# Macaron layer with expert feed-forward on one core: up products in three PSUM banks, down products three tiles behind, three banks left for the other steps

## The chip, the core and the metric

The kernel runs on one core of a Trainium2 chip. The metric is the device time of one execution in microseconds (us); lower is better. The core has five engines that run their own instruction streams and meet at semaphores: TensorE (PE; its weight loads are PEld), VectorE (DVE), ScalarE (ACT), GpSimd (POOL) and SyncE (SP), which here only issues DMAs. A name with a q (SPq, ACTq, POOLq) is that engine's instruction sequencer issuing a DMA. Matrix products land in PSUM, which the program uses as eight banks of 128 x 512 float32.

## The reference, cut to what matters

4096 tokens of width 128 go through a feed-forward layer of 12 experts, a gated recurrent mixer, and the same feed-forward again:

```python
x = x + 0.5 * ffn(layernorm(x))      # x: (8, 512, 128)
x = x + mixer(layernorm(x))
x = x + 0.5 * ffn(layernorm(x))

def ffn(x):                          # E = 12 experts, K = 3 chosen, H = 512
    logits = x @ Wg
    topw, sel = top_k(logits, 3);  topw = softmax(topw)
    h = gelu(x @ Wup[e] + bup[e])    # 128 -> 512, exact GELU
    y = h @ Wdown[e] + bdown[e]      # 512 -> 128
    return sum over the 3 chosen e of topw * y

def mixer(x):                        # per sequence of 512 tokens
    u = silu(x @ Wg + bg) * (x @ Wi + bi)
    y = Cp * (Bp * A^t convolved with u along t) + Dp * u
    y = layernorm(y) * gamma + beta
    y = silu(y @ Wfg + bfg) * (y @ Wfu + bfu) @ Wfd + bfd
    return y @ Wo + bo
```

## The kernel before

**Tiles and phases.** The tokens are split into two halves h = 0 and 1 of 2048. Only the three chosen experts of a token are computed: the rows of one half are sorted by expert into 59 tiles of 128 rows (NTL = 59, in 15 groups of up to four, NG = 15). There are four phases n = 0 to 3: first feed-forward of half 0 and of half 1, then second feed-forward of half 0 and of half 1, so 236 tiles i = 59 n + k (list TILES). All engines walk the same list of slots i, each in its own order.

**One tile.** TensorE's up(i) (L863-L877) makes 4 products of 128x128 into one PSUM bank HB[i % 2] (banks 0 and 1); ScalarE's gelu(i) (L1028-L1038) turns them into hT[i % 3]; down(i) (L879-L887) accumulates four products into a bank YB[i % 2] (banks 2 and 3); VectorE's bias_down(i) (L1562-L1569) adds the bias into Ys. The float32 products run as two passes, so a tile's up counts as 8 matmul records in the trace, and its down as 8. In slot i TensorE does up(i), then the downs that the function downs(i) names, then the transpose of the next group of rows (turn_x, L837-L846), then side steps:

```python
for i in range(NI):
    ...
    up(i)
    for n, j in firsts(i)[1]:
        turn_first(n, j)
    for x in downs(i):
        down(x)
    if next_group(i) is not None:
        turn_x(next_group(i))
    for step in SLOTS["P"][i]:
        side(step)
```

Before the change downs(i) is tile i - 2. VectorE does bias_down of the same tile at the head of its slot i, and its own side steps after it.

**Side steps.** The table CHAIN places the mixer and the routing of the next feed-forward into the slots of phases 1 and 2, one column for each quarter q = 0 to 3 of a half. In order: G0/G2 add the gathered expert outputs to X (VectorE, L1121, L1139), S1 norm, G scale (ACT L944), A1 transpose, A2 two products of 512 columns (banks drained by ACT L968/L969 and VectorE L1220), C1 to C3 the recurrence, A3 transpose, S3 norm, A4 transpose, A5 two products, U5 (L1242, L1244), A7 product, added to X by VectorE (L1248), T transpose of X, N norm and scale (ACT L958), L routing logits (PE L767, read by VectorE from L1169 on), K counts (PE L793-L797), from which VectorE writes the scatter positions SX (L1211).

**Banks of the other steps.** Banks 4 to 7 are handed out by the function ring(): each step takes the bank that by the slot table comes free first, and its first write waits for the semaphore that tells that the previous user of this bank was read (bank() and drained()).

**GpSimd** (L644-L690) moves rows by indirect DMA: gather_x (L651) fetches the tiles of phase 0; scatter_x (L664) writes the normalised rows of one half, sorted by expert, to HBM, 48 DMAs a half; gather_y (L677) fetches a half's 48 blocks of expert outputs back; scatter_y (L686) writes the outputs of phase 3. Between the DMAs of phases 0 to 2 stands a memset of 0.33 us (L644) as a pause. Its order is fixed: 59 gathers and 48 scatters for half 1 (phase 0), then 48 gathers and 48 scatters for each of phases 1 and 2, then 48 gathers and 59 scatters mixed. The first scatter of a quarter waits for ACT's N and for SX; the first gather_y waits until the phase's last groups of Ys are stored.

**Turn of a phase.** SyncE loads the first rows of the new phase (load_rows, L505) once three quarters are scattered; TensorE meets them in slot k = 58, where turn_first stands between up(i) and the down. SyncE stores a finished group of Ys in slots with k % 4 == 2 (store_y, L534). The last group of a phase is stored by ScalarE in two parts (L1059), behind gelu of k = 0 and k = 1 of the next phase; the second part waits for bias_down of the last tile.

## Time and profile before

| | us |
|---|---|
| median of 3 runs | 695.61 (695.18 to 696.0) |
| the profiled execution | 694.77 |
| its span, first to last instruction | 693.0 |
| PE busy | 582.4 (84%) |
| POOL busy | 515.7 (74%) |
| ACT busy | 418.9 (60%) |
| DVE busy | 350.6 (51%) |
| mean granted TensorE clock | 0.926 |

The span is what the trace covers; 1.8 us of the profiled execution lie around it. Busy shares are averages over the whole span. An instruction that only waits or issues a DMA is not counted as busy, so the gap between two indirect DMAs on POOL appears as "idle before". In brackets behind a row stands the idle time of that engine just before it and the instruction that ended it.

### The profile page before, as it was taken

The page shows a single profiled execution, that of the slowest core. Times are in us where ns is not written, and L with a number is a line of the kernel's source. Part 1 is how long each engine was busy: PE and PEld are TensorE (multiplying, and loading weights), DVE is VectorE, ACT ScalarE, POOL GpSimd, SP SyncE. Part 2 cuts the span into 40 slices and gives each one's busy share as a digit, 9 for nine tenths or more (in the row PEclk, how much of TensorE's full clock was granted, in tenths as well). Part 3 has the DMA queues.
Part 4 walks back from the last instruction along what each step waited for, and adds up shares of the span by engine and source line. Part 5 has one row for each costly group of instructions (what it writes and reads, how often), then busy time and mean ns, then how long its engine had stood idle before and what let it go on. Part 6 is the DMA issues. An engine that isn't in the chain of part 4 may idle for free. (4 is left out here: it accounts for less than half of the span.)

```text
span 693.0 us, 17992 instructions
## 1 busy us (share of the span) xinstructions
PE 582.4 (84%) x4591; PEld 544.2 (79%) x4591; DVE 350.6 (51%) x1636; ACT 418.9 (60%) x1280; POOL 515.7 (74%) x731
## 2 busy tenths in 40 slices
PE   8379999888599898899958888989995989999604
PEld 7269999888599788688958777878895989999501
DVE  5954463541014576787704748798660622323206
ACT  2546776554266786587627568768772856666313
POOL 1168888888888887058888888607888877777773
PEclk9769999999799999899989999999997999999956
DMA  8575767586497665356638875634655888776136
GB/s 222 191 182 164 211 186 207 163 221 178 124 262 222 199 192 165 83 145 181 186 100 255 224 240 170 177 98 144 202 175 141 239 259 252 231 213 194 50 129 200
DMA packets 121845, 127.88 MB, mean 185 GB/s; under 512 B 17178, under 2 KB 84561, under 8 KB 121749
## 3 DMA queue, kind: packets, MB, share of 16 engines
q1 hardware_dynamic: 106452, 99.52, 49.1%
q0 software_dynamic: 12992, 26.11, 13.6%
q10 hardware_dynamic: 2304, 1.11, 0.6%
q8 instruction: 42, 0.69, 0.5%
q14 instruction: 55, 0.44, 0.2%
HBM read 96.62 MB, written 30.79 MB: 184 GB/s over the span
## 5 line engine op out<-in xcount | busy, mean ns | idle before, releaser
L1036 ACT ACTIVATE hT<-ps,BU 128x128 f32<-128x128 f32 x944 | 269.0, 371 | 129.8 <-PE ps L872 127.8
L872 PE MATMUL ps<-xT,WU 128*128 128x128 f32 x1888 | 261.2, 283 | 12.6 <-DMA WU<-in_L_ffn_Wup_dram 7.5
L885 PE MATMUL ps<-WD,hT 128*128 x1888 | 259.2, 282 | 12.9 <-DVE Ys L1568 11.8
L872 PEld LDWEIGHTS ps<-xT,WU 128*128 128x128 f32 x1888 | 239.4, 198 | 24.5 <-issue 15.1
L885 PEld LDWEIGHTS ps<-WD,hT 128*128 128x128 f32 x1888 | 238.0, 198 | 16.2 <-issue 16.2
L664 POOL DMA_INDIRECT xs<-XN,SX x144 | 144.3, 1002 | 75.3 <-issue 47.8
L1568 DVE TENSOR_TENSOR Ys<-ps,BD 128x128 f32<-128x128 f32 x236 | 67.5, 289 | 227.8 <-PE ps L885 223.4
L677 POOL DMA_INDIRECT YG<-ys,SY x144 | 150.2, 1043 | 30.3 <-issue 29.4
L644 POOL MEMSET breath<- 128x256 f32 x299 | 98.7, 330 | 0.2
L651 POOL DMA_INDIRECT xl<-xn,SG x59 | 60.0, 1017 | 22.2 <-DVE SG L1505 12.7
L686 POOL DMA_INDIRECT yk<-Ys,row x59 | 59.0, 1000 | 18.1 <-issue 14.7
L1139 DVE SCALAR_TENSOR_TENSOR X<-YG,WK,X 128x128 f32<-128x128 f32 x96 | 26.6, 346 | 31.0 <-DMA YG<-ys,SY 30.9
L1013 ACT ACTIVATE xT<-ps 128x512 f32<-128x512 f32 (+1 forms) x55 | 32.6, 593 | 11.8 <-PE ps L842 8.1
L842 PE MATMUL ps<-ident,xl 128*128 128x128 f32 x216 | 33.0, 275 | 6.1 <-DMA xl<-xn,SG 6.1
L1026 ACT ACTIVATE xT<-ps 128x128 f32<-128x128 f32 x20 | 5.6, 281 | 46.6 <-PE ps L853 46.0
L1121 DVE SCALAR_TENSOR_TENSOR X<-YG,WK,X 128x128 f32<-128x128 f32 x48 | 16.9, 352 | 32.8 <-DMA YG<-ys,SY 31.4
L842 PEld LDWEIGHTS ps<-ident,xl 128*128 128x128 f32 x216 | 25.4, 142 | 6.8 <-issue 6.8
L918 PE MATMUL ps<-WD,ident 128*128 128x512 f32 x12 | 7.9, 813 | 22.8 <-ACT WD L1072 22.8
L853 PE MATMUL ps<-ident,xl 128*128 128x128 f32 x20 | 6.5, 337 | 23.6 <-DMA xl<-xs 22.4
L918 PEld LDWEIGHTS ps<-WD,ident 128*128 128x128 f32 x12 | 2.9, 255 | 27.2 <-ACT WD L1072 24.8
L853 PEld LDWEIGHTS ps<-ident,xl 128*128 128x128 f32 x20 | 3.4, 168 | 24.3 <-issue 24.3
L1072 ACT ACTIVATE WD<-WD,WK 128x128 f32<-128x128 f32 x24 | 7.2, 387 | 24.6 <-DMA WD<-yk 24.6
(256 smaller groups left out, 594.4 us busy)
## 6 DMA issues: line engine op xcount, KB each, us to landing
WU<-in_L_ffn_Wup_dram SPq DMA_DIRECT2D x236, 256.0 KB
ys<-Ys SPq DMA_DIRECT2D x42, 256.0 KB, 2.9
xl<-xs SPq DMA_DIRECT2D x118, 66.0 KB, 2.0
xl<-xs SPq DMA_DIRECT2D x59, 64.0 KB, 1.8
WD<-in_L_ffn_Wdown_dram SPq DMA_DIRECT2D x12, 256.0 KB, 5.3
WD<-yk SPq DMA_DIRECT2D x4, 768.0 KB, 7.1
xs<-XN,SX POOLq DMA_INDIRECT x144
YG<-ys,SY POOLq DMA_INDIRECT x144, 3.5
```

Source lines behind the costliest of these rows:

```text
L644: po.on(e.memset(breath[:], 0.0))
L651: e.indirect_dma_start(xl[m % NXL][:, k % 4, 0:D], None, xn0, bass.IndirectOffsetOnAxis(SG[:, k:k + 1], 0), bounds_check=x_top, oob_is_err ...
L664: e.indirect_dma_start(xs[h], bass.IndirectOffsetOnAxis(SX[h][:, k, t:t + 1], 0), XN[h][:, t, :], None, bounds_check=row_top, oob_is_err=F ...
L677: e.indirect_dma_start(YG[:, t, k, :], None, ys[h], bass.IndirectOffsetOnAxis(SY[h][:, q, k, t % 4:t % 4 + 1], 0), bounds_check=y_top, oob ...
L686: e.indirect_dma_start(yk, bass.IndirectOffsetOnAxis(row[g % NROW][:, k % 4:k % 4 + 1], 0), Ys[(3 * NG + g) % NYS][:, k % 4, :], None, bou ...
L842: i = e.transpose(ps[:, j * P:(j + 1) * P], xl[m % NXL][:, j, 0:D], ident[:])
L872: x = e.matmul(HB[i % 2][:, c * P:(c + 1) * P], WU[i % NW][:, c * P:(c + 1) * P], xT[m % 2][:, j * P:(j + 1) * P], start=True, stop=True)
L885: x = e.matmul(YB[i % 2][:, 0:D], hT[i % 3][:, c * P:(c + 1) * P], WDf[:, bass.ds(r + c * P, P)], start=(c == 0), stop=(c == C - 1))
L1013: e.activation(xT[m % 2][:, 0:w], psum[USED[("X", m, 0, 0)][0][0]][:, 0:w], ACT.Copy).then_inc(s_xh, 1)
L1036: x = e.activation(hT[i % 3][:, c * P:(c + 1) * P], HB[i % 2][:, c * P:(c + 1) * P], ACT.Gelu, bias=BU[:, bass.ds(b + c, 1)])
L1139: i = e.scalar_tensor_tensor(x, YG[:, j, k, :], WK[h][:, j, k:k + 1], x, ALU.mult, ALU.add)
L1568: e.tensor_tensor(Ys[m % NYS][:, k % 4, :], YB[i % 2][:, 0:D], BD[:, bass.ds(bd_at.pop((m, k % 4)), D)], ALU.add).then_inc(s_Y, 1)
```

## The change

Up products take three banks (HB = banks 0 to 2, up(i) waits for gelu(i - 3)); down products and bias_down run three tiles behind, still in two banks (YB = banks 3 and 4); there are four hT buffers; the other steps have banks 5 to 7, handed out anew by ring(), with another reading time for step A3. SyncE stores a group one slot later (k % 4 == 3, and k = 58), and ScalarE stores the two parts of the last group behind gelu of k = 1 and k = 2.

```diff
@@ -37,6 +37,11 @@
 NXL = 3
 NYS = 6
 NROW = 7
+LAG = 3
+NHB = 3
+NHT = 4
+BANK = NHB + 2
+NSIDE = 8 - BANK
 RSQRT_SEED = float(0x5F3759DF)
 
 R2, R1, R0 = 0.375145406, -3.335914569, 5.001549558
@@ -145,12 +150,12 @@
 
 
 
-READ = {("A2", 1): 2, ("A3", 0): 3, ("A5", 1): 2}
+READ = {("A2", 1): 2, ("A3", 0): 3.5, ("A5", 1): 2}
 
 
 def downs(i):
 
-    return [i - 2, i - 1, i] if i == NI - 1 else [i - 2] if i >= 2 else []
+    return list(range(i - LAG, NI)) if i == NI - 1 else [i - LAG] if i >= LAG else []
 
 
 def next_group(i):
@@ -199,13 +204,13 @@
 def ring():
 
     used, last = {}, {}
-    free, now, n = [0] * 4, -1, 0
+    free, now, n = [0] * NSIDE, -1, 0
 
     def take(step, count):
         nonlocal n
         for u in range(count):
-            b = min(range(4), key=lambda x: (free[x], (x - n) % 4))
-            used.setdefault(step, []).append((4 + b, last.get(b)))
+            b = min(range(NSIDE), key=lambda x: (free[x], (x - n) % NSIDE))
+            used.setdefault(step, []).append((BANK + b, last.get(b)))
             last[b] = (step, u)
             free[b] = now + READ.get((step[0], u), 1)
             n = b + 1
@@ -246,7 +251,7 @@
             return ctx.enter_context(nc.semaphore(name))
 
         psum = [ctx.enter_context(nc.psum_tensor(f"ps{i}", [P, 512], F32)) for i in range(8)]
-        HB, YB = psum[0:2], psum[2:4]
+        HB, YB = psum[0:NHB], psum[NHB:NHB + 2]
 
         xs = [nc.dram_tensor(f"xs{h}", [ROWS, DX[h]], F32, kind="Internal").ap() for h in range(NH)]
         xn0 = nc.dram_tensor("xn0", [1 + NT * P, D], F32, kind="Internal").ap()
@@ -334,7 +339,7 @@
 
         xl = [sb(f"xl{i}", [P, 4, DX[1]]) for i in range(NXL)]
         xT = [sb(f"xT{i}", [P, 512]) for i in range(2)]
-        hT = [sb(f"hT{i}", [P, HID]) for i in range(3)]
+        hT = [sb(f"hT{i}", [P, HID]) for i in range(NHT)]
         Ys = [sb(f"Ys{i}", [P, 4, D]) for i in range(NYS)]
         eq, dk = sb("eq", [P, 4, 2]), sb("dk", [P, 4])
         row = [sb(f"row{i}", [P, 4], U32) for i in range(NROW)]
@@ -561,7 +566,7 @@
                 if i + 4 < NI:
                     load_w(i + 4)
 
-                if n < 3 and k % 4 == 2 and k >= 4:
+                if n < 3 and k >= 4 and (k % 4 == 3 or k == NTL - 1):
                     store_y(m - 1)
                 if n + 1 < NPH and k in (NTL - 3, NTL - 2):
                     load_rows(NG * (n + 1) + k - (NTL - 3))
@@ -866,10 +871,10 @@
                 m, j = NG * n + k // 4, k % 4
                 e.wait_ge(s_w[i % NW], 16 * (i // NW + 1))
                 e.wait_ge(*((s_xh, m - n - 1) if k >= singles(n) else (s_xh0, single(n, k) + 1)))
-                if i >= 2:
-                    e.wait_ge(s_h, i - 1)
+                if i >= NHB:
+                    e.wait_ge(s_h, i - NHB + 1)
                 for c in range(C):
-                    x = e.matmul(HB[i % 2][:, c * P:(c + 1) * P], WU[i % NW][:, c * P:(c + 1) * P],
+                    x = e.matmul(HB[i % NHB][:, c * P:(c + 1) * P], WU[i % NW][:, c * P:(c + 1) * P],
                                  xT[m % 2][:, j * P:(j + 1) * P], start=True, stop=True)
                 x.then_inc(s_up, 1)
 
@@ -882,7 +887,7 @@
                 if i >= 2:
                     e.wait_ge(s_Y, i - 1)
                 for c in range(C):
-                    x = e.matmul(YB[i % 2][:, 0:D], hT[i % 3][:, c * P:(c + 1) * P], WDf[:, bass.ds(r + c * P, P)],
+                    x = e.matmul(YB[i % 2][:, 0:D], hT[i % NHT][:, c * P:(c + 1) * P], WDf[:, bass.ds(r + c * P, P)],
                                  start=(c == 0), stop=(c == C - 1))
                 x.then_inc(s_dn, 1)
 
@@ -911,11 +916,11 @@
             for x, q in enumerate((0, 2)):
                 g = NQ + q
                 e.wait_ge(*drained(LAST[x]))
-                e.matmul(psum[4 + x][:], ident[:], X[:, 4 * g:4 * g + 4, :].rearrange("p t d -> p (t d)"),
+                e.matmul(psum[BANK + x][:], ident[:], X[:, 4 * g:4 * g + 4, :].rearrange("p t d -> p (t d)"),
                          start=True, stop=False)
                 for k in range(K):
                     e.wait_ge(s_fs, K * x + k + 1)
-                    i = e.matmul(psum[4 + x][:].rearrange("p (t d) -> p t d", d=D), ident[:], YL[:, 4 * q:4 * q + 4, k, :],
+                    i = e.matmul(psum[BANK + x][:].rearrange("p (t d) -> p t d", d=D), ident[:], YL[:, 4 * q:4 * q + 4, k, :],
                                  start=False, stop=(k == K - 1))
                 i.then_inc(s_fp, 1)
 
@@ -1030,10 +1035,10 @@
                 n, h, k = TILES[i]
                 b = b_at.pop((NG * n + k // 4, k % 4))
                 e.wait_ge(s_up, i + 1)
-                if i >= 3:
-                    e.wait_ge(s_dn, i - 2)
+                if i >= NHT:
+                    e.wait_ge(s_dn, i - NHT + 1)
                 for c in range(C):
-                    x = e.activation(hT[i % 3][:, c * P:(c + 1) * P], HB[i % 2][:, c * P:(c + 1) * P], ACT.Gelu,
+                    x = e.activation(hT[i % NHT][:, c * P:(c + 1) * P], HB[i % NHB][:, c * P:(c + 1) * P], ACT.Gelu,
                                      bias=BU[:, bass.ds(b + c, 1)])
                 x.then_inc(s_h, 1)
 
@@ -1051,11 +1056,11 @@
                 if k == NTL - 1 and n + 1 < NPH:
                     turn_first(n + 1, 0)
                 gelu(i)
-                if k < 2 and n:
+                if 1 <= k < 3 and n:
 
                     m = NG * n - 1
-                    a, b = (0, size(NG - 1) - 1) if k == 0 else (size(NG - 1) - 1, size(NG - 1))
-                    e.wait_ge(s_Y, NTL * n - 1 + k)
+                    a, b = (0, size(NG - 1) - 1) if k == 1 else (size(NG - 1) - 1, size(NG - 1))
+                    e.wait_ge(s_Y, NTL * n - 2 + k)
                     e.dma_start(ys[(n - 1) % 2].rearrange("(j p) d -> p j d", p=P)[:, 4 * (NG - 1) + a:4 * (NG - 1) + b, :],
                                 Ys[m % NYS][:, a:b, :]).then_inc(s_ys[m % NYS], 16)
                 if next_group(i) is not None:
@@ -1074,7 +1079,7 @@
             for x, q in enumerate((0, 2)):
                 g = NQ + q
                 e.wait_ge(s_fp, x + 1)
-                e.activation(X[:, 4 * g:4 * g + 4, :].rearrange("p t d -> p (t d)"), psum[4 + x][:], ACT.Copy
+                e.activation(X[:, 4 * g:4 * g + 4, :].rearrange("p t d -> p (t d)"), psum[BANK + x][:], ACT.Copy
                              ).then_inc(s_fe, 1)
 
         @block.vector
```

The instructions of TensorE in slot k = 36 of phase 2, just ahead of the first scatter of half 1. Names: ps is a PSUM bank, xl the rows of the next group, eW2 the table of experts, wgc the routing weights, sT0 the transposed X of quarter 0, s_u5 the semaphore of U5, s_X that of the addition L1248, s_xh that of the evacuated transposes. Before:

```order
L842 MATMUL ps7<-ident,xl1 128x128 [waits s_xl1,s_e1]
L842 MATMUL ps7<-ident,xl1 128x128 x3
L438 TENSOR_LOAD eW2 [waits s_tab]
L767 MATMUL ps4<-wgc,sT0 128x12 [waits s_u5,s_wc,s_te]
L767 MATMUL ps4<-wgc,sT0 128x12 x3
L741 MATMUL ps6<-ident,X 128x128 [waits s_X]
L741 MATMUL ps6<-ident,X 128x128 x3
L872 MATMUL ps1<-xT1,WU5 128x128 [waits s_h,s_xh,s_w5]
```

The same place after the change:

```order
L847 MATMUL ps5<-ident,xl1 128x128 [waits s_xl1,s_e1]
L847 MATMUL ps5<-ident,xl1 128x128 x3
L443 TENSOR_LOAD eW2 [waits s_tab]
L772 MATMUL ps6<-wgc,sT0 128x12 [waits s_X,s_wc,s_te]
L772 MATMUL ps6<-wgc,sT0 128x12 x3
L746 MATMUL ps5<-ident,X 128x128 [waits s_xh,s_X]
L746 MATMUL ps5<-ident,X 128x128 x3
L877 MATMUL ps2<-xT1,WU5 128x128 [waits s_h,s_xh,s_w5]
```

The order is the same; the logits of quarter 0 now lie in the bank that A7 of quarter 1 used, so they wait for s_X, which the next transpose waited for already.

The instructions of ScalarE at the start of phase 1, from the gelu of k = 0 to the evacuation of the second group (ys0 is the stored output, xT the transposed rows, taba the table of the first groups). Before:

```order
L1036 ACTIVATE hT2<-ps1,BU 128x128
L1059 DMA ys0<-Ys2 128x2x128 [waits s_Y]
L1026 ACTIVATE xT1<-ps5 128x128 [waits s_xp0]
...
L1036 ACTIVATE hT0<-ps0,BU 128x128
L1059 DMA ys0<-Ys2 128x128 [waits s_Y]
L1026 ACTIVATE xT1<-ps6 128x128 [waits s_xp]
...
L1036 ACTIVATE hT1<-ps1,BU 128x128
```

The same place after the change:

```order
L1041 ACTIVATE hT3<-ps2,BU 128x128
L1031 ACTIVATE xT1<-ps5 128x128 [waits s_xp0]
...
L1041 ACTIVATE hT0<-ps0,BU 128x128
L1064 DMA ys0<-Ys2 128x2x128 [waits s_Y]
L1031 ACTIVATE xT1<-ps6 128x128 [waits s_xp]
...
L1041 ACTIVATE hT1<-ps1,BU 128x128
L1064 DMA ys0<-Ys2 128x128 [waits s_Y]
L443 TENSOR_LOAD eB1 [waits s_taba]
L1018 ACTIVATE xT0<-ps7 128x512 [waits s_up,s_xp]
```

Both stores have moved behind the gelu of the next tile; the second now stands between the gelu of k = 2 and the evacuation of the second group.

## Rows read from the trace of the kernel before

**Rows 1.** The page, costliest groups: GpSimd's scatters and gathers; busy, mean | idle before.

```profile
L664 POOL DMA_INDIRECT xs<-XN,SX x144 | 144.3, 1002 | 75.3 <-issue 47.8
L677 POOL DMA_INDIRECT YG<-ys,SY x144 | 150.2, 1043 | 30.3 <-issue 29.4
```

**Rows 2.** The waits, GpSimd's: us in total, times, longest.

```profile
POOL xs L664 <- issue: 47.8, 143, 24.2
...
POOL xs L664 <- ACT XN L958: 27.5, 1, 27.5
```

**Rows 3.** The timeline of GpSimd at its restarts: start us, us, what.

```profile
200.59 1.04 POOL L677 DMA_INDIRECT YG<-ys,SY  x1 [0.16 <-issue]
...
301.36 1.03 POOL L664 DMA_INDIRECT xs<-XN,SX  x1 [27.51 <-ACT XN L958]
...
372.68 1.04 POOL L677 DMA_INDIRECT YG<-ys,SY  x1 [0.16 <-issue]
...
470.62 1.03 POOL L664 DMA_INDIRECT xs<-XN,SX  x1 [24.19 <-issue]
...
542.56 1.04 POOL L677 DMA_INDIRECT YG<-ys,SY  x1 [0.16 <-issue]
...
682.96 1.02 POOL L677 DMA_INDIRECT YG<-ys,SY  x1 [0.30 <-issue]
```

**Rows 4.** The timeline, phase 3: the twentieth bias_down (first of the x2) and its scatter.

```profile
579.57 0.70 DVE L1568 TENSOR_TENSOR Ys<-ps,BD 128x128 f32<-128x128 f32 x2
...
587.75 0.99 POOL L686 DMA_INDIRECT yk<-Ys,row  x1 [0.31 <-issue]
```

**Rows 5.** The timeline, phase 2, slots k = 30 to 36.

```profile
448.11 1.67 DVE L1139 SCALAR_TENSOR_TENSOR X<-YG,WK,X 128x128 f32<-128x128 f32 x6 [3.57 <-DMA YG<-ys,SY]
...
452.91 1.19 PE L885 MATMUL ps<-WD,hT 128*128 x8 [2.60 <-DVE Ys L1568]
...
464.19 0.68 DVE L1248 TENSOR_TENSOR X<-X,ps 128x512 f32<-128x512 f32 x1
...
464.48 0.96 PE L767 MATMUL ps<-wgc,sT 128*128 128x12 f32 x8
...
465.47 0.41 DVE L1169 MAX8 V<-ps 128x8 f32<-128x12 f32 x4 [0.41 <-PE ps L767]
...
467.83 0.20 PE L793 MATMUL ps<-M,LT 128*128 128x48 bf16 x1
```

**Rows 6.** Windows: busy PE, PEld, DVE, ACT, POOL (x), clock, DMA share.

```profile
448.11:464.87 16.76, 13.63 (x106) 11.91 (x105) 15.58 (x71) 10.15 (x30) 0.00 (x0) 1.00 0.43 126
275.90:301.40 25.50, 22.04 (x147) 19.15 (x146) 20.26 (x98) 15.90 (x45) 0.04 (x1) 0.87 0.30 79
```

**Rows 7.** The timeline, phase 1, slots k = 31 to 38.

```profile
275.95 1.67 DVE L1139 SCALAR_TENSOR_TENSOR X<-YG,WK,X 128x128 f32<-128x128 f32 x6 [3.95 <-DMA YG<-ys,SY]
...
285.17 1.12 PE L741 MATMUL ps<-ident,sT 128*128 128x128 f32 x4 [3.24 <-DVE sT L1230]
```

**Rows 8.** The timeline of ScalarE after each turn: the second store, at the first also its gelu.

```profile
194.45 0.37 ACTq L1059 DMA_DIRECT2D ys<-Ys  x1
195.20 1.14 ACT L1036 ACTIVATE hT<-ps,BU 128x128 f32<-128x128 f32 x4
...
365.66 0.34 ACTq L1059 DMA_DIRECT2D ys<-Ys  x1
...
536.23 0.34 ACTq L1059 DMA_DIRECT2D ys<-Ys  x1
```

**Rows 9.** ScalarE's DMA queue (q10) from 198.6 to 199.1 us: packets, MB, share.

```profile
q10 hardware_dynamic: 8, 0.00, 2.2%
```

**Rows 10.** The same queue from 539.6 to 540.0 us.

```profile
q10 hardware_dynamic: 5, 0.00, 1.8%
```

**Rows 11.** The tile view of ys, DMAs that read or write it.

```profile
DMA to landing us min/median/max: 2.2/3.3/5.6
```

**Rows 12.** The waits, TensorE's own for a gelu.

```profile
PE ps L872 <- ACT hT L1036: 2.1, 3, 1.0
```

## Prediction

> **What bounds the kernel now.** The page comes first, and it misleads if it is read by busy shares: TensorE is busy 84% of the span and GpSimd 74%, so the change seems to touch the bound engine. The second look is at what GpSimd's 26% are. Its indirect DMAs are issued one behind the other, and the time between two is counted as idle: 30.3 us before 144 gathers is 0.21 us each, and of the 75.3 us before the scatters 27.5 and 24.2 are single waits, which leaves 23.6 us over 142, or 0.17 us each [rows 1, 2]. From its first gather of expert outputs at 200.59 to its last one at 682.96 GpSimd therefore stops twice only, for 27.51 us until 301.36 and for 24.19 us until 470.62; at 372.68 and 542.56 it passes from scatters to gathers with its usual pause of 0.16 us [rows 3]. So the time is made of stretches in which GpSimd works through a fixed list, and of two links between them. I call them link A (phase 1, slots k = 31 to 38) and link B (phase 2, k = 30 to 37): GpSimd has fetched the last expert output of a half, VectorE adds it to X, and GpSimd can go on only when TensorE, ScalarE and VectorE have walked on to the slot in which quarter 0 is scattered.
>
> Third, is GpSimd really on its own in phase 3, where its scatters need bias_down? I paired the n-th scatter with the n-th bias_down of that phase. The tightest of the 59 pairs is the twentieth: bias_down ends at 579.57 + 0.29 = 579.86 (half of the row of two), the scatter starts at 587.75, so there are 7.9 us to spare [rows 4]. The chain of waits on the page leads through TensorE in this phase, but TensorE has slack there.
>
> Fourth, who is late inside the links. Both begin with VectorE idle for the gathered rows (3.95 us before 275.95, 3.57 us before 448.11): whatever TensorE gains or loses ahead of them, up to those 3.6 us, is given back there [rows 5, 7]. In link B VectorE is busy 15.58 of 16.76 us up to 464.87, the end of the addition that closes A7 of quarter 1 (464.19 + 0.68) [rows 5, 6]. In link A TensorE waits 3.24 us for VectorE's recurrence before 285.17, and the granted clock of the stretch is 0.87, a mix of the full 2.4 GHz and the halved 1.2 GHz, against 1.00 in link B [rows 6, 7].
>
> **The change, part by part.**
>
> *Down products three tiles behind, third HB bank, fourth hT buffer.* No instruction is added. up(i) may now start one gelu earlier, down(i) has one tile more of room behind gelu. What this can save is what TensorE loses to a late gelu: 2.1 us in 3 waits over the whole kernel, none in a link [rows 12]. YB keeps two banks, and VectorE's bias_down has moved back by the same one slot as the down, so a down in slot i still needs the bias_down of VectorE's slot i - 2. The wait of 2.60 us at 452.91 stays: there down(149) waited for tile 147 in slot 151, and now down(148) waits for tile 146 in the same slot [rows 5]. Each slot between the first and the last still holds one up and one down, so the turns of the phases keep their length; the missing down at the start comes back in slot 235, which runs four. Saved on the path: 0. In phase 3 bias_down comes one slot (about 2 us) later against 7.9 us of room [rows 4]: 0.
>
> *Three banks for the other steps.* The question for each step is whether the new predecessor in its bank had been read, by the trace of before, when the step wrote. Nearly all have room. One step of link B has not: the logits of quarter 0 start at 464.48, and now they take the bank of A7 of quarter 1, which VectorE has read only at 464.87 [rows 5]. The hand-over between the two engines is short (the logits end at 464.48 + 0.96 = 465.44, and VectorE starts on them at 465.47); I allow 0.05 to 0.25 us. The logits start at 464.92 to 465.12, 0.44 to 0.64 us late, and everything behind them is one chain: VectorE waits for them already (0.41 us before 465.47), then TensorE's counts at 467.83 wait for VectorE, then SX, then the scatter at 470.62. Earlier it can't come, since VectorE is busy without a break up to the addition. Cost: +0.5 us. In link A no wait ahead of the scatter is lengthened; one step behind its counts waits about 0.2 us, where GpSimd runs again: 0.
>
> *Stores of the last group one slot later.* This is the move that reaches GpSimd, since gather_y waits for these rows in HBM. At the first turn the second store was issued at 194.45; now it stands behind the gelu of k = 2, which ends at 195.20 + 1.14 = 196.34, 1.9 us later [rows 8]. Its last packets ran up to 199.1 [rows 9], 4.6 us after the issue; GpSimd was free at 200.59 - 0.16 = 200.43 [rows 3]. With 4.6 us the data are there at 200.9, 0.5 us late; at the third turn the same transfer took 3.8 us (536.23 to 540.0) [rows 8, 10], and with that they come at 200.1, in time. I take +0.3. Second turn: 365.66 + 1.9 + 4.6 = 372.2 against 372.52: 0. Third: 536.23 + 1.9 + 3.8 = 541.9 against 542.40: 0, at most 0.3 with 4.6. The slowest landing of a DMA on this tensor is 5.6 us [rows 11]; with that the three are late by 1.5, 0.6 and 1.3 us, which is the upper end. On ScalarE the evacuation of the next rows stands behind the store, about 0.4 us later, in a ramp that ends in GpSimd's slack: 0. SyncE's stores move one slot, and nothing on its queue behind them is on the path: the rows for the turn are requested before.
>
> The Trainium skill ("DMA: Bandwidth & Descriptors", Anatomy of one DMA) gives a fixed cost of about 2.0 us and little more for 64 KB. By that the first store would land at about 198.5, and this term would be nothing; the trace does not agree (4.6 and 3.8 us with other transfers in the queues), and the sum goes by the trace.
>
> **Sum.** 0 + 0.5 + 0.3 = +0.8 us. Against the profiled execution's 694.77 this gives 695.6; the median of the runs stands 0.84 us above that execution, so the median should be 695.61 + 0.8 = **696.4 us**. Bounds of the same case: nothing at the stores and 0.44 in link B gives 696.05; 0.64 + 0.5 + 0.3 + 0.2 for small bank waits gives 697.2. About 0.2% (1.4 us) is what a measurement of this kernel can tell from no change.
>
> **Rivals.**
>
> *Faster: TensorE's holes count after all.* If the extra tile of room takes TensorE's waits for gelu (2.1 us) and shortens the 2.60 us hole of link B, up to 4.7 us go and 0.8 come: 691.7; with half of it, 694.1. For it: TensorE is the busiest engine, 84%. Against it: the hole is ended by VectorE through a bank pair that the change leaves at two, and only 3 waits are gelu's. Chance 0.10.
> The Trainium skill ("Perfetto Trace Analysis", Optimization Strategy) reads a gap that repeats on the engine that should be saturated as a possible sign that buffers in PSUM are too few, which speaks for this rival. The rows above name GpSimd as the saturated engine, and its two gaps are no buffer's.
>
> *Slower: the late stores hold GpSimd at the turns.* Place: the first gather of each of the phases 1 to 3. It decides once the second store needs more than 4.1 us (200.43 - 196.34) at the first turn. At 5.6 us in all three it costs 3.4 us, with link B 3.9: 699.5; at 5.2 us in the first and third, 1.1 + 0.9 + 0.2 + 0.5 = 2.7: 698.3. For it: the weight loads are issued at the same time and the queues are full. Against it: the two landings shown took 4.6 and 3.8. Chance 0.12.
>
> *Slower: TensorE's clock falls in link B too.* Link A's wait of 3.24 us lies in a stretch at 0.87; the 2.60 us of link B left it at 1.00 [rows 6, 7]. Link A lost (1 - 0.87) x 25.5 = 3.3 us of full-speed time; the same in link B would make the logits late by up to 3.3 us beyond VectorE's end: 699.7. The wait itself does not grow, so I give 0.05. The clock in link A could equally stay up (at most 3.3 us won), which I count in the faster chance, 0.02.
>
> **How the numbers follow.** The forecast has 0.71, of which 0.05 lies above 697.0 by its own bounds and the spread of the runs (0.4 us each way). Slower by over 0.2%: 0.05 + 0.12 + 0.05 = 0.22; faster: 0.10 + 0.02, less 0.02 for a gain too small to tell = 0.10; within 0.2%: 0.68. The range leaves out the far ends of the rivals: 694.6 to 698.6.
>
> **What would show it.** Right: GpSimd stops twice again, for about 27.5 and 24.7 us; the first gathers of phases 1 to 3 follow the last scatter by 0.2 to 0.7 us; the logits of link B start right at the end of VectorE's addition. The bank term is wrong if the logits still start ahead of it, the store term if the gather at the first turn waits over 1 us or not at all. The whole is wrong if GpSimd has other waits, or if a link is over 2 us shorter or longer.

## The result, and the profile after

The changed kernel takes 700.19 us (median of 10 runs, 697.88 to 702.64) against 695.07 (10 runs, 692.43 to 696.08): ratio 1.0078, 95% interval 1.0058 to 1.0097, slower by 5.1 us. The prediction was 696.4 with a range up to 698.6: outside its range. Its profiled execution took 697.25 us (span 695.2, mean clock 0.916), less than every one of the ten others, so this one profile shows only part of the loss; two more profiles of the same kernel stand in the table and with the experiments.

GpSimd's work is what it was. The page's costliest groups, busy, mean | idle before (compare [rows 1]):

```profile
L669 POOL DMA_INDIRECT xs<-XN,SX x144 | 144.4, 1003 | 77.2 <-issue 48.6
L682 POOL DMA_INDIRECT YG<-ys,SY x144 | 149.0, 1035 | 31.8 <-issue 30.8
```

Scatters and gathers last the same; the idle time ahead of the scatters is 1.9 us longer, of the gathers 1.5 us. Its waits (compare [rows 2]):

```profile
POOL xs L669 <- issue: 48.6, 143, 25.0
...
POOL xs L669 <- ACT XN L963: 28.7, 1, 28.7
...
POOL YG L682 <- DMA ys<-Ys: 1.0, 1, 1.0
```

and its timeline at the restarts, in order of time, with the idle time before in brackets (compare [rows 3]):

```profile
201.49 1.05 POOL L682 DMA_INDIRECT YG<-ys,SY  x1 [1.03 <-DMA ys<-Ys]
...
302.89 1.03 POOL L669 DMA_INDIRECT xs<-XN,SX  x1 [28.65 <-ACT XN L963]
...
374.36 1.04 POOL L682 DMA_INDIRECT YG<-ys,SY  x1 [0.33 <-issue]
...
471.96 1.03 POOL L669 DMA_INDIRECT xs<-XN,SX  x1 [24.98 <-issue]
...
544.40 1.05 POOL L682 DMA_INDIRECT YG<-ys,SY  x1 [0.63 <-issue]
...
685.20 1.00 POOL L682 DMA_INDIRECT YG<-ys,SY  x1 [0.30 <-issue]
```

A line that did not exist before stands there: GpSimd waits for a DMA that writes ys, at the first turn. The usual pause before such a gather is 0.16 us, so the three turns waited 0.87, 0.17 and 0.47 us, and the two long waits are 1.1 and 0.8 us longer. The bracket at the first turn, 1.03 us, is over the 1 us that the prediction had set as the sign that its store term is wrong.

Link B with its timeline (compare [rows 5]) and both links as windows, busy PE, PEld, DVE, ACT, POOL (x), clock, DMA share, from VectorE's last sums to GpSimd's restart:

```profile
448.35 0.88 DVE L1144 SCALAR_TENSOR_TENSOR X<-YG,WK,X 128x128 f32<-128x128 f32 x3 [1.78 <-DMA YG<-ys,SY]
...
462.04 0.16 DVE L1118 SCALAR_TENSOR_TENSOR na<-mv,nr 128x4 f32<-128x4 f32 x1
462.57 0.29 DVE L1573 TENSOR_TENSOR Ys<-ps,BD 128x128 f32<-128x128 f32 x1 [0.36 <-issue]
...
464.92 0.68 DVE L1253 TENSOR_TENSOR X<-X,ps 128x512 f32<-128x512 f32 x1
465.52 0.28 DVE L1573 TENSOR_TENSOR Ys<-ps,BD 128x128 f32<-128x128 f32 x1
466.82 0.33 DVE L1174 MAX8 V<-ps 128x8 f32<-128x12 f32 x3 [1.01 <-PE ps L772]
```

```profile
465.75 1.03 PE L772 MATMUL ps<-wgc,sT 128*128 128x12 f32 x8 [0.79 <-DVE X L1253]
```

```profile
277.18:302.89 25.71, 19.22 (x125) 17.19 (x124) 20.23 (x97) 13.35 (x39) 0.00 (x0) 0.80 0.25 73
448.36:471.97 23.61, 21.17 (x155) 17.64 (x154) 20.70 (x105) 17.71 (x48) 0.01 (x1) 1.00 0.43 126
```

The reader is to see two things. The logits now start 0.15 us after the addition's end at 465.60, and wait 0.79 us for it; before they ran beside it. And the addition itself starts 16.56 us into the link (464.92 - 448.36), where it was 16.08 [rows 5]: VectorE has lost 0.36 us in an idle spot ahead of a bias_down that before followed without a break.

**A ledger for all runs.** In the table and the texts below a turn's wait is the first gather's start less that of the last scatter, less 1.47 us, the value at all three turns of the kernel before. The landing is the time from the last gather of a half to VectorE's sums that use it. A link runs from there to GpSimd's restart. By rounding the last digit can differ by one from the rows shown. Each experiment's ratio is to runs of the kernel before that were timed with it (medians 694.94 us for e1 to e4, 693.84 for e5, e6, e8 and e9, 694.45 for e7, 694.39 for f1 to f3).

| us | turns 1, 2, 3 | landing, link A | clock A | landing, link B | clock B | profiled |
|---|---|---|---|---|---|---|
| before | 0, 0, 0 | 3.43, 25.41 | 0.87 | 3.01, 22.51 | 1.00 | 694.77 |
| after | 0.87, 0.17, 0.47 | 4.28, 25.71 | 0.80 | 2.70, 23.61 | 1.00 | 697.25 |
| a2_look (same kernel) | 1.87, 0.67, 0.94 | 4.04, 25.89 | 0.80 | 2.71, 23.59 | 1.00 | 699.11 |
| a3_look (same kernel) | 2.95, 0.66, 0.71 | 3.24, 26.00 | 0.80 | 3.32, 23.61 | 1.00 | 700.27 |
| e1_banks | 0, 0, 0.28 | 3.30, 25.66 | 0.87 | 3.01, 23.11 | 1.00 | 695.04 |
| e2_lag | 2.90, 0.18, 0.52 | 4.04, 25.29 | 0.80 | 3.46, 23.52 | 0.93 | 701.10 |
| e3_late_store | 1.11, 0, 1.34 | 3.25, 25.57 | 0.80 | 3.12, 22.51 | 1.00 | 696.61 |
| e4_early_store | 1.32, 0, 0 | 4.28, 25.98 | 0.80 | 3.37, 23.59 | 1.00 | 698.85 |
| e5_lag_early | 0, 0, 0.32 | 3.68, 25.61 | 0.80 | 2.69, 22.58 | 1.00 | 693.09 |
| e5b_look (same kernel) | 0.92, 0, 0 | 4.21, 26.03 | 0.80 | 2.78, 22.59 | 1.00 | 695.83 |
| e6_sp_store | 1.31, 0, 0 | 3.56, 25.42 | 0.80 | 3.45, 23.40 | 0.93 | 697.45 |
| e7_one_bank | 0, 0, 0 | 3.74, 25.67 | 0.87 | 3.01, 23.12 | 1.00 | 695.53 |
| e8_early_wait | 0.47, 0, 0 | 4.06, 25.50 | 0.80 | 2.66, 23.22 | 1.00 | 695.11 |
| e9_store_two_late | 2.21, 0.58, 2.17 | 3.23, 25.20 | 0.86 | 3.46, 22.50 | 1.00 | 699.56 |
| f1_earlier_store | 0, 0, 0 | 3.30, 24.50 | 0.93 | 3.77, 23.43 | 0.93 | 694.96 |
| f2_sp_later | 0.66, 0, 0 | 2.73, 25.92 | 0.87 | 3.56, 23.51 | 0.93 | 696.83 |
| f3_changed_mended | 0.61, 0, 0 | 4.09, 25.06 | 0.86 | 2.62, 23.60 | 1.00 | 696.90 |

### The profile page after: what moved, and what is told of

The parts are those of the page before. It is cut to its first block and busy times, and to the rows that moved or that the text cites. A ratio compares the mean times of both kernels' runs of the same rounds, so it can differ in the third digit from the quotient of the medians.

```text
span 695.2 us, 17990 instructions
## 1 busy us (share of the span) xinstructions
PE 584.3 (84%) x4591; PEld 546.4 (79%) x4591; DVE 351.0 (50%) x1636; ACT 417.9 (60%) x1280; POOL 514.5 (74%) x731
## 3 DMA queue, kind: packets, MB, share of 16 engines
q10 hardware_dynamic: 2304, 1.11, 0.6%
## 5 line engine op out<-in xcount | busy, mean ns | idle before, releaser
L923 PEld LDWEIGHTS ps<-WD,ident 128*128 128x128 f32 x12 | 2.9, 255 | 25.2 <-ACT WD L1077 23.1
L1077 ACT ACTIVATE WD<-WD,WK 128x128 f32<-128x128 f32 x24 | 7.2, 387 | 23.6 <-DMA WD<-yk 23.6
```

## The experiments

The edits are cut to the lines that matter: where ScalarE's stores change their slot, the part of the group and the semaphore value that they wait for move with it.

**e1_banks**: three HB banks, four hT buffers and three banks for the other steps, but the lag and the stores of before (against the changed kernel).

```diff
-LAG = 3
+LAG = 2
-                if n < 3 and k >= 4 and (k % 4 == 3 or k == NTL - 1):
+                if n < 3 and k % 4 == 2 and k >= 4:
-                if 1 <= k < 3 and n:
+                if k < 2 and n:
```

> Three up banks, four hT buffers and three banks for the other steps, but downs two tiles behind and all stores where they were before. The whole change cost 5.4 us (0.78%). Theory S (the stores of the last group come too late for GpSimd's first gather of a phase): only the wait of the logits in link B is left, +0.5 to +1.3 us, ratio 1.001 to 1.002, and GpSimd starts gathering 0.16 us behind its last scatter in all three phases. Theory B (the cost is the banks of the other steps): +4 to +5.5 us, ratio 1.006 to 1.008, with link A or B two us longer or more.

695.74 us (12 runs), ratio 1.002 (1.0001 to 1.004). The logits of link B wait for the addition, at the turns almost nothing waits. Link B is 0.60 us longer, of which the logits' own delay is 0.53. The ratio would be 1.4 us; its interval is too wide to say whether the other 0.8 us is anything.

**e2_lag**: lag three with the late stores, but two HB banks and four for the other steps (against the changed kernel; A3's reading time is 3 again, so the four banks are handed out as before).

```diff
-NHB = 3
+NHB = 2
```

> Downs three tiles behind, four hT buffers and the later stores, but two up banks and four banks for the other steps, handed out exactly as before. Theory S: +4 to +5 us, ratio 1.006 to 1.007; GpSimd waits 1 us or more at the first gather of phase 1 and of phase 3; link B stays at 24.2 us. Theory B: within 0.5 us of before.

700.24 us (6 runs), ratio 1.0073 (1.0048 to 1.0098): nearly the whole loss, without the banks. The ledger's row shows 3.6 us at the turns, 2.90 of it at the first; the third waited 0.52, less than the 1 us expected. Its link B is 23.52, longer than expected without the banks; there the clock is 0.93.

**e3_late_store**: the kernel before, ScalarE's two stores behind the gelus of k = 1 and 2.

```diff
-                if k < 2 and n:
+                if 1 <= k < 3 and n:
```

> The kernel before with one edit: ScalarE's two stores of the last group stand behind gelu of k = 1 and 2 (issued 1.9 us later). Theory S: +3.5 to +5 us, ratio 1.005 to 1.007, waits of GpSimd at the turns as in the changed kernel. Theory B: no difference, at most +0.3 us.

697.92 us (12 runs), ratio 1.0037 (1.0018 to 1.0057). GpSimd's timeline at the first and third turns:

```profile
201.82 1.04 POOL L677 DMA_INDIRECT YG<-ys,SY  x1 [1.27 <-DMA ys<-Ys]
...
545.07 1.04 POOL L677 DMA_INDIRECT YG<-ys,SY  x1 [1.50 <-DMA ys<-Ys]
```

Half of the change's loss is had by these few lines alone, but less than the 3.5 to 5 us expected, and ScalarE's timeline shows that the edit moved the second store by less than a slot:

```profile
194.50 0.62 ACT L1036 ACTIVATE hT<-ps,BU 128x128 f32<-128x128 f32 x2
194.85 0.34 ACTq L1059 DMA_DIRECT2D ys<-Ys  x1
```

The store left 0.35 us into the gelu of k = 2 and not at its end: in this kernel the bias_down of the last tile had ended 1.1 us before, and nothing held the sequencer. From the up of k = 1 at this turn, the store follows by 3.62 us here, by 2.52 in before and by 4.41 in all three profiles of the changed kernel and in e2_lag. So this edit delays it by 1.1 us, the change by 1.9. In after it left at 195.38, just behind the bias_down of the last tile, which the lag has moved one slot back:

```profile
195.06 0.29 DVE L1573 TENSOR_TENSOR Ys<-ps,BD 128x128 f32<-128x128 f32 x1 [1.60 <-PE ps L890]
```

What sets the store's time in the changed kernel is thus the late down and its bias_down as much as the store's place behind a gelu; both end at the same moment there (195.35 and 195.37).

**e4_early_store**: the changed kernel with its late downs caught up at each turn, so that ScalarE's stores keep their old slots (k < 2).

```diff
+    if n and k < LAG:
+        return [i - LAG, i - LAG + 1] if k == 0 else [i - LAG + 1] if k == 1 else []
```

> The changed kernel, but at a turn of phase the downs catch up: two in slot k = 0, one in k = 1, none in k = 2, so that ScalarE's stores can stand behind gelu of k = 0 and 1 as before. Theory S: most of the loss is undone, +0.5 to +1.5 us to before (link B's wait stays), ratio 1.001 to 1.002. Theory B: as slow as the changed kernel, +5 us.

698.81 us (12 runs), ratio 1.004 (1.0021 to 1.0058). Half of the loss goes, not most of it as expected, and the first turn still waited 1.32 us: its second store left at 195.43, not at 194.45 as before, though it stood in the same slot. Of these 0.98 us, 0.33 are there when TensorE starts on the first rows (186.29 against 185.96), and 0.65 come from slot 0, which now holds two downs, much of them at half clock: the up of k = 1 starts 6.62 us behind the first rows and not 5.97. In the five profiles with this catching up (e4_early_store, e5_lag_early, e5b_look, e8_early_wait, f2_sp_later) it is 6.5 to 7.0 us, in the ten with one down in slot 0 it is 4.9 to 6.3.

**e5_lag_early**: e4_early_store with two HB banks and four others (A3's reading time 3), so the lag with its catching up.

```diff
-NHB = 3
+NHB = 2
```

> The lag of three tiles alone: two HB banks, four side banks, four hT buffers, down products three tiles behind but caught up at each turn (two downs in slot 0, one in slot 1, none in slot 2), so that ScalarE's two stores stay behind the gelus of k = 0 and 1; SyncE's stores stay at k % 4 == 3. Theory 'the lag costs by itself' (VectorE's bias_down with its wait for a stored group now stands between the short operations of link B, and the first sums of link A wait 0.6 to 0.9 us longer for the gathered rows): ratio 1.002 to 1.004, link B 22.9 to 23.1 us against 22.5, gather landing of link A 4.0 to 4.3 against 3.4, third turn's wait 0. Rival 'the lag is free and e2's rest was TensorE's half clock in its link B': ratio 1.000 to 1.001, link B 22.4 to 22.7, landing 3.3 to 3.5.

695.66 us (11 runs), ratio 1.0033 (1.0021 to 1.0046): by the ratio the lag, with its catching up, costs by itself. But its profile has link B at 22.58, where 22.9 to 23.1 was expected, and no wait at the first two turns, and so it is no proof of where the cost lies: that execution, 693.09, was the fastest of the eleven.

**e6_sp_store**: the kernel before, SyncE's stores at k % 4 == 3.

```diff
-                if n < 3 and k % 4 == 2 and k >= 4:
+                if n < 3 and k >= 4 and (k % 4 == 3 or k == NTL - 1):
```

> The kernel before with SyncE's stores of expert outputs one slot later (k % 4 == 3, next to the loads of the next rows) and nothing else. Theory 'SyncE's stores delay the gathered rows of link A': landing 4.0 to 4.3 us against 3.4, and through it +0.6 to +0.9 us, ratio about 1.001. Rival 'the landing is later through the lag': landing 3.3 to 3.5, all turns and links as before, ratio 1.000.

694.0 us (12 runs), ratio 1.0006 (0.9993 to 1.0018); landing 3.56, near the rival's 3.3 to 3.5. SyncE's slot costs nothing that these runs can tell. The profiled execution was the slowest of the twelve (697.45 us), and it shows two things that I had taken for effects of the change: 1.31 us at the first turn, with ScalarE's stores in their places of before (the second left at 195.65, 1.2 us later than in the profile of before), and link B at clock 0.93.

**e8_early_wait**: e4_early_store, with bias_down's wait for the stored group set behind the tile before.

```diff
-                if k % 4 == 0 and m >= NYS:
-                    e.wait_ge(*stored(m - NYS))
...
                                 ALU.add).then_inc(s_Y, 1)
+                if i + 1 < NI:
+                    n, h, k = TILES[i + 1]
+                    m = NG * n + k // 4
+                    if k % 4 == 0 and m >= NYS:
+                        e.wait_ge(*stored(m - NYS))
```

> The changed kernel with the downs caught up at a turn and ScalarE's stores in their old slots (as in e4_early_store), and with VectorE's wait for the stored group set behind the bias_down of the tile before, not ahead of that of the group's first tile. Theory 'the gap of 0.36 us in link B is that wait': the gap ahead of tile 150's bias_down goes, link B 23.1 to 23.3 us against 23.6, total 0.3 to 0.5 us under e4_early_store. Rival 'the gap is bias_down itself in a place where VectorE had no room': link B stays at 23.5 to 23.7.

696.42 us (5 runs), ratio 1.0034 (1.0021 to 1.0047). VectorE's timeline at the place of the gap:

```profile
461.28 0.17 DVE L1123 SCALAR_TENSOR_TENSOR na<-mv,nr 128x4 f32<-128x4 f32 x1
461.39 0.29 DVE L1576 TENSOR_TENSOR Ys<-ps,BD 128x128 f32<-128x128 f32 x1
461.60 0.49 DVE L1102 BATCH_NORM_AGGREGATE mv<-st 128x2 f32<-128x6 f32 x4
...
463.86 0.68 DVE L1258 TENSOR_TENSOR X<-X,ps 128x512 f32<-128x512 f32 x1
```

The gap is gone, and the addition starts 16.20 us into the link (463.86 - 447.66) instead of 16.56; link B is 23.22, at the same clock of 1.00. So the gap was the second wait of that bias_down; the profile shows nothing that it waited for, and the store of the group in question, six groups back, had been issued more than 40 us earlier. The median is no proof of the 0.4 us: 1.0034 against e4_early_store's 1.004 is inside the noise, and these are five runs.

**e9_store_two_late**: the kernel before, ScalarE's stores two slots late.

```diff
-                if k < 2 and n:
+                if 2 <= k < 4 and n:
```

> The kernel before with ScalarE's two stores behind the gelus of k = 2 and 3, two slots late. Theory 'a store is in reach of the gathers 1.3 to 1.5 us after its last packet, so the first turn had no room': the turns wait 3.0, 1.8 and 2.6 us (each +2 us over the store one slot late, less what room there was), total +7 to +7.5 us, ratio 1.010 to 1.011. Rival 'the last packet is the landing' (what the prediction used): 2.3, 0.3 and 1.3 us, +3.9 us, ratio 1.0055. Rival 'the cost is not the delay but a collision with the loads of that moment': no more than one slot late, 1.003 to 1.004.

700.62 us (6 runs), ratio 1.0105 (1.0082 to 1.0128), what the first theory gives, and nearly twice what the prediction's reading of the packets gives. GpSimd's timeline at the turns:

```profile
202.88 1.05 POOL L677 DMA_INDIRECT YG<-ys,SY  x1 [2.38 <-DMA ys<-Ys]
...
375.64 1.04 POOL L677 DMA_INDIRECT YG<-ys,SY  x1 [0.74 <-issue]
...
547.42 1.17 POOL L677 DMA_INDIRECT YG<-ys,SY  x1 [2.34 <-DMA ys<-Ys]
```

The waits of this profile, 2.21, 0.58 and 2.17, sum to 5.0 us, between the 7.4 and the 3.9 of the two; the profiled execution (699.56) is 1.1 us under its kernel's median, and its second store left at 197.14, where two full slots would have been 198.2.

**a2_look, a3_look, e5b_look**: the changed kernel twice more and e5_lag_early once more, unchanged, for profiles of usual executions.

> The changed kernel once more, for a second profile: the profiled execution shown (697.25 us) was under all ten others (697.88 to 702.64), so that some 3 us of a usual execution are in no row yet. Theory T (the turns): a usual execution waits longer at the first turn, 2 to 3 us as in e2_lag, not 0.86, and gives it all to the end. Theory C (the clock): link B runs at a granted clock under 0.9 as in e2_lag and is 24 to 26 us long, not 23.6. Theory G: the excess lies in stretches in which GpSimd works (its gathers 1 us longer in e2_lag), in neither turns nor links.

> The changed kernel a third time, for the same question as a2_look: T puts the excess over 697.25 us into the turns, C into link B with a granted clock under 0.9, G into GpSimd's own stretches.

> The lag alone with early stores (e5_lag_early) once more: its profiled execution of 693.09 us was the fastest of eleven, its median 695.66 us, 1.8 us over the kernel before. T puts 1 to 2 us into the first turn, C into link B (23.5 us and more, clock under 0.9), and theory 'VectorE order' puts 0.5 us into link B at full clock and 0.6 to 0.9 into the landing of link A's rows.

699.11, 700.27 and 695.83 us. Theory T holds: both new profiles of the changed kernel have link B at 23.6 us and full clock, as after had, but 3.5 and 4.3 us at the turns, not 1.5. The changed kernel's a3_look, ScalarE's timeline with the second store behind the gelu of k = 2:

```profile
195.97 1.14 ACT L1041 ACTIVATE hT<-ps,BU 128x128 f32<-128x128 f32 x4
197.11 0.35 ACTq L1064 DMA_DIRECT2D ys<-Ys  x1
```

and GpSimd's timeline at its three turns:

```profile
204.15 1.04 POOL L682 DMA_INDIRECT YG<-ys,SY  x1 [3.12 <-DMA ys<-Ys]
...
377.25 1.29 POOL L682 DMA_INDIRECT YG<-ys,SY  x1 [0.83 <-DMA ys<-Ys]
...
548.04 1.04 POOL L682 DMA_INDIRECT YG<-ys,SY  x1 [0.88 <-DMA ys<-Ys]
```

In after the same store left at 195.38:

```profile
194.24 1.13 ACT L1041 ACTIVATE hT<-ps,BU 128x128 f32<-128x128 f32 x4
195.38 0.35 ACTq L1064 DMA_DIRECT2D ys<-Ys  x1
```

1.73 us later in the store, 0.43 more until its last packet, 0.50 more from there to the gather, less 0.57 that GpSimd's own last scatter was later, are the 2.09 us more of wait.

Why the store is later can be seen on TensorE from the first rows of the phase to the up of k = 1. In after:

```profile
185.96 0.45 PE L858 MATMUL ps<-ident,xl 128*128 128x128 f32 x1 [8.80 <-DMA xl<-xs]
...
188.50 1.64 PE L877 MATMUL ps<-xT,WU 128*128 128x128 f32 x8
...
190.08 1.06 PE L890 MATMUL ps<-WD,hT 128*128 x8
190.97 1.06 PE L877 MATMUL ps<-xT,WU 128*128 128x128 f32 x8
```

and in a3_look:

```profile
186.66 0.45 PE L858 MATMUL ps<-ident,xl 128*128 128x128 f32 x1 [9.48 <-DMA xl<-xs]
...
189.27 1.92 PE L877 MATMUL ps<-xT,WU 128*128 128x128 f32 x8
...
191.19 1.68 PE L890 MATMUL ps<-WD,hT 128*128 x8
192.70 1.06 PE L877 MATMUL ps<-xT,WU 128*128 128x128 f32 x8
```

TensorE started on the rows 0.70 us later, and the stretch up to the up of k = 1 took 6.04 us and not 5.01, because TensorE, idle for 8.8 and 9.5 us before, ran more of it at half clock: its mean granted clock is 0.52 there, against 0.63 in after. Together that is the store's 1.73 us. In before the same stretch took 5.97 us. So after owes its early store, only 0.93 us later than in before, to a short stretch of half clock: 1.9 us of delay less 0.96.

e5b_look has 0.92 us at the first turn, 0.8 more of landing than before, 0.6 more in link A, and link B as before.

**e7_one_bank**: the kernel before; only the logits of link B take the bank of A7 of quarter 1.

```diff
+            if step == ("L", 1, 0, 1):
+                b = used[("A7", 1, 1, 1)][0][0] - 4
```

> The kernel before with one step's bank changed: in the half of phase 2 the logits of quarter 0 take the bank of A7 of quarter 1, as three banks would make them; all else keeps its four banks (later steps' banks shift, with their predecessors long read). Theory 'this one conflict is the banks' cost': logits 0.5 us later, link B 23.0 to 23.1 us, total +0.5 us, ratio 1.0005 to 1.001 (e1_banks had 1.002). Rival 'the three banks cost in other places too': link B 23.0 to 23.1 here as well, but the ratio of e1_banks is reached only with all three banks, here under 1.0005.

695.09 us (12 runs), ratio 1.0003 (0.9987 to 1.0018). The timeline of that place:

```profile
464.50 0.68 DVE L1250 TENSOR_TENSOR X<-X,ps 128x512 f32<-128x512 f32 x1
...
465.32 1.03 PE L769 MATMUL ps<-wgc,sT 128*128 128x12 f32 x8 [0.37 <-DVE X L1250]
466.39 0.41 DVE L1171 MAX8 V<-ps 128x8 f32<-128x12 f32 x4 [1.02 <-PE ps L769]
```

Link B is 23.12 us, as with all three banks (23.11): this one conflict is all that they cost there. The ratio is too wide to tell 0.6 us from nothing.

**f1_earlier_store**: the kernel before, both late downs in slot 0 of the next phase, the second store ahead of the gelu of k = 1.

```diff
+    if n and k < 2:
+        return [i - 2, i - 1] if k == 0 else []
...
+                if k == 1 and n:
+                    store_last(n, k)
                 gelu(i)
-                if k < 2 and n:
+                if k == 0 and n:
+                    store_last(n, k)
```

> The kernel before (lag two, two HB banks) with the last down of a phase brought into the next phase's slot 0 and ScalarE's second store set ahead of the gelu of k = 1, not behind it: the second store leaves some 1.2 us earlier, the first stays. Theory 'the first turn of the kernel before stands at its limit, and in its slower executions GpSimd waits there too (1.3 us in e6_sp_store's profile, whose ScalarE stores were the old ones)': turn 1 waits 0 in the profile with 2.5 us and more between last packet and gather, median 0.3 to 1 us lower, ratio 0.9985 to 0.9995, and the highest times nearer. Rival 'the turns of the kernel before have room, the store's time is the late packets of full queues whenever it is issued': last packet still near 199.0, ratio 1.000. Rival 'the two downs in slot 0 delay the new phase's rows': ratio over 1.001.

695.06 us (12 runs), ratio 1.0006 (0.999 to 1.0022): no gain. The store left at 193.54, 0.9 us earlier, the turns waited for nothing, and the time stayed. So the kernel before can win little at the turns; it stands near the edge. The links show another exchange, in windows:

```profile
275.96:300.46 24.50, 21.39 (x147) 18.46 (x146) 20.21 (x97) 16.46 (x45) 0.00 (x0) 0.93 0.31 82
447.34:470.77 23.43, 19.81 (x136) 16.31 (x135) 20.84 (x105) 15.35 (x43) 0.00 (x0) 0.93 0.32 97
```

Link A is 0.9 us shorter at a clock of 0.93 and link B 0.9 longer at 0.93.

**f2_sp_later**: e5_lag_early, SyncE's stores yet a slot later, behind the loads of rows and weights.

```diff
-                if n < 3 and k >= 4 and (k % 4 == 3 or k == NTL - 1):
-                    store_y(m - 1)
+                if n < 3 and k >= 8 and k % 4 == 0:
+                    store_y(m - 2)
+                if n < 3 and k == NTL - 1:
+                    store_y(m - 1)
```

> The lag alone with early stores (e5_lag_early), SyncE's stores of expert outputs set one slot later again, behind the next rows' and weights' loads (k % 4 == 0), so that no load stands behind a store that waits for the late bias_down. Theory 'SyncE's held loads delay the landing of link A's last gathers' (in lag-three kernels four weight loads leave together while they land, in lag-two kernels three): landing 3.3 to 3.5 us in link A, not 3.7 to 4.3, ratio 1.002 to 1.003. Rival 'the landing is later because TensorE arrives early and asks for its weights then': landing 3.7 to 4.3 as in e5_lag_early and e5b_look, ratio 1.003.

696.64 us (12 runs), ratio 1.0029 (1.001 to 1.0048). The landing of link A is 2.73 us, less than in any other profile, and the time is no better. So in this one profile the short landing went with SyncE's order, and the loss stayed. The ratio does not separate the two theories, which had 1.002 to 1.003 and 1.003.

**f3_changed_mended**: the changed kernel with f1_earlier_store's stores, and all late downs in slot 0.

```diff
+    if n and k < LAG:
+        return list(range(i - LAG, i)) if k == 0 else []
```

> The changed kernel (lag three, three HB banks, three banks for the other steps) with all late downs of a phase in the next one's slot 0 and ScalarE's stores behind the gelu of k = 0 and ahead of that of k = 1. Theory of the sum (turns 3.1 us, link B 1.1 us, link A and landing 0.9 us of the 5.1): the turns wait 0 to 0.5 us in all, the rest stays, ratio 1.0025 to 1.0035. Rival 'the turns' waits follow the lag, not the place of the store' (e4_early_store still waited 1.3 us at turn 1): turn 1 over 1 us, ratio 1.004 and more.

697.48 us (12 runs), ratio 1.0039 (1.0022 to 1.0056). The turns wait 0.61 us in all, link B is 23.60. Half of the loss is mended, half stays; the measured ratio lies above the theory's 1.0035 and at the rival's edge, but the rival's price at the turn, over 1 us, did not come. All three late downs now fall into the half-clock stretch, and the up of k = 1 starts 8.04 us behind the first rows.

## Why the prediction was wrong, step by step

**Right: what bounds the kernel.** The bottleneck reading held in every run: GpSimd's two stops and its three turns are where the time changes, and the differences that could be placed lie there or in GpSimd's own gathers. The third bank for up products and TensorE's few waits for gelu brought nothing, as the prediction had it; the faster rival did not come.

**Right: the mechanism and size of the bank term.** Predicted +0.44 to 0.64 us through the logits of link B; e1_banks shows 0.53 of delay and link B +0.60, e7_one_bank +0.61 with that one bank alone.

**Wrong, the step that failed: "Its last packets ran up to 199.1, 4.6 us after the issue ... With 4.6 us the data are there at 200.9".** I took the last packet for the moment at which GpSimd may go. In every profile in which a gather waited for a store, it started 1.2 to 2.0 us after the last packet of that store: for after 1.29, 1.36 and 1.54 us (packets to 200.20, 373.00 and 542.86, gathers at 201.49, 374.36 and 544.40). At the first turn of before the distance was 1.55 (199.04 to 200.59), with a pause of 0.16: it had next to no room, where the prediction saw 1.3 us of it (199.1 to 200.43). With 1.5 us behind the last packet (the middle of the distances just named), the prediction's own rows give (an estimate) +1.9 us at the first turn for +1.9 us of delay, 0 at the second and +0.8 at the third (539.97 + 1.9 + 1.5 = 543.4 against 542.56), and 695.61 + 0.5 + 2.7 = 698.8. So this step accounts for 2.4 of the 3.8 us by which the forecast was short; the rest falls to the two steps below.

The Trainium skill ("DMA: Bandwidth & Descriptors", Anatomy of one DMA) says that most of a DMA's fixed cost comes after the last byte, since the semaphore's update waits for the receipt of the target memory. It says this of DMAs that GpSimd issues; this store goes through ScalarE's hardware queue [rows 9], and these traces show 1.2 to 2.0 us from last packet to gather for it, which points the same way. What the 1.2 to 2.0 us consist of no run here shows. The prediction quoted the page's 2.0 us as a total; what decided was where that time lies.

**Wrong, a size in the same step: how long the packets take.** The store of the second part is one tile. From issue to last packet it took 4.8, 3.8 and 3.4 us in after, 5.2, 4.1, 3.8 in a2_look and 5.3, 4.2, 4.1 in a3_look; I used 4.6, 4.6 and 3.8. That the DMA engines are full at the first turn can be read from the last but one number of this window of the kernel before, a DMA share of 0.98:

```profile
192.00:202.00 10.00, 8.69 (x78) 8.49 (x78) 1.46 (x5) 5.58 (x21) 8.98 (x14) 1.00 0.98 290
```

The two together, on the mean of the three profiles of the changed kernel: the gather came at 202.88 (201.49, 203.00, 204.15), where the prediction had the data at 200.9. Of these 2.0 us, 0.5 are the packets (5.1 and not 4.6) and 1.5 lie behind them. The store itself left at 196.35 on the mean (195.38, 196.55, 197.11), and the prediction had 196.34. That this agrees so closely is luck: single executions lie up to 1 us to either side, and the reason was another in part, since the last bias_down, one slot later by the lag, holds the store too.

**Wrong: "Down products three tiles behind ... 0".** Two parts. First, the lag puts the bias_down that opens a group of four between the short operations of VectorE's norm in link B, where its wait for the stored group shows as 0.36 us. In e5b_look the addition is 0.5 us late too, and the link is not: the logits had gone ahead, and VectorE's 0.41 us of slack before them [rows 5] took it up. Only with the banks of the change does this delay reach the path. So two terms that I cost apart, 0 and 0.5, make 1.1 together. e8_early_wait takes 0.4 of it away.

Second, with the stores in their old slots the lag still costs: ratios 1.0033 and 1.0029, some 2 us. In the profiles I can place parts of it. Link A is entered with TensorE further ahead, waits longer, and runs at a clock of 0.80 in eight of the ten lag-three profiles (0.86 or more in five of the seven others; the other two, at 0.80, have 25.57 and 25.42 us, so the clock alone does not explain the length); it is 25.7 us on the mean against 25.35, and the landing before it 3.9 against 3.4. The turns wait 0.4 us more even with early stores (0.7 on the mean of e4_early_store, e5_lag_early, e5b_look, e8_early_wait, f2_sp_later and f3_changed_mended, 0.3 in the five lag-two profiles with early stores); for these 0.4 us the rows have a cause, the catching up: with it the up of k = 1 at the first turn comes 6.7 us behind the first rows on the mean, without it 5.6, and the store with it. Against that, the landing of link B is 0.3 us shorter and the gathers of both halves take 0.7 us less. This leaves some 0.3 us, and the rest of the 2 us is not placed.

**The sum, for the three profiles of the changed kernel against before:** turns 1.5, 3.5 and 4.3, mean +3.1; landing and link A +0.4 and +0.5; landing and link B -0.1 and +1.1; together +5.0. The gathers of the two halves are 1.5 us shorter, the stretch up to the last scatter of phase 0 is 0.4 longer, the rest 0.1: +4.0, against a difference of the profiled times of 4.1 (698.9 - 694.8). The medians differ by 5.1. How far the shorter gathers are an effect of the change stays open: before has the longest of the seven lag-two profiles (144.3 us in both halves, e1_banks 143.4).

**The rivals.** "The late stores hold GpSimd at the turns" was the right one, and its chance of 0.12 too small. Its condition was even stated, a store that needs over 4.1 us, and of the two times given as evidence against it, 4.6 and 3.8, the first already fulfils it; and both were last packets, behind which the gathers that waited came 1.2 to 2.0 us later. Even so its price, 699.5 at most, was short. "TensorE's clock falls in link B too" happens, but no profile ties it to the change, whose three profiles have 1.00: 0.93 stands in four of the seventeen profiles, two with lag two (e6_sp_store, f1_earlier_store) and two with lag three (e2_lag, f2_sp_later), and costs 0.9 to 1.0 us, not 3.3.

**What stays open.** Some 1.7 us of the lag's own cost. The lag was run with late stores or with a catching up that puts more downs into slot 0, never without both, so it has no run by itself. And why TensorE gets its full clock back earlier in one execution than in another: from the first rows to the up of k = 1 it is 4.9 to 6.3 us at the first turn of the ten profiles without extra downs there, and the idle time before does not order them (7.20 us before 5.97, 8.80 before 5.01, 10.90 before 6.25).

## What to carry to other kernels

The last packet of a store is not its landing. Where a consumer waits for a DMA that wrote to HBM, take the time from issue to the consumer's start in a place where it really waited, or add what stood behind the last packet in such places, here 1.2 to 2.0 us; a margin under that is no margin.

A delay on an engine with slack and a dependency that uses up this slack are each cheap alone and cost in full together; so cost them together before writing two zeros.

One profile is one execution. When it is quicker than all the other runs, its waits are a lower end; with two more profiles the mean at the turns went from 1.5 to 3.1 us.

An edit that puts a thing back in its old slot does not put it back at its old time. Measure when it happens: in e4_early_store the store was 1 us late in its old slot, and in e3_late_store it was 0.8 us early for its new one.

## What the runs showed of the hardware

A wait that is fulfilled already, standing as the second one ahead of an instruction between operations of 0.16 us, cost VectorE 0.36 us of idle time (after; 0.36 and 0.37 in e4_early_store, e5_lag_early and e5b_look); set behind the tile before it left no idle time there (e8_early_wait).

A store on ScalarE's queue with no wait left to hold it was issued 0.35 us into the gelu that stands ahead of it (e3_late_store), and not at its end, 0.8 us later.

After 7.2 to 11.4 us without work at the first turn TensorE ran eight products in 2.07 us, and in 1.06 at full clock. How much of the following work it did at the lower clock differed between executions of one kernel: a mean of 0.63 in after and 0.52 in a3_look up to the up of k = 1, and 1.03 us between them.

TensorE's clock in a link differs between executions of one kernel's stretch in steps: 0.80, 0.87, 0.93 and 1.00 for a mix of the full 2.4 GHz and the halved 1.2 GHz. Link B is 22.5 us at 1.00 and 23.4 at 0.93 with the old banks (f1_earlier_store, e6_sp_store), link A 24.5 at 0.93 and 25.4 to 25.7 at 0.87 without the lag. At 0.80 and without the lag link A is 25.4 and 25.6 (e6_sp_store, e3_late_store), no longer than at 0.87. The missing share of full clock would be 1.6 us of link B's 23.4; 0.9 were lost. VectorE is busy for 20.84 of the 23.43 us in f1_earlier_store, which may be why.
